# One operand of three VectorE grid operations read from PSUM copies instead of SBUF

**Profile.** One profiled execution on the slowest core, in us unless ns is written; L12 is line 12 of the kernel. 1 busy time (PEld: TensorE's weight loads), 2 busy tenths in 40 slices (PEclk: granted clock), 3 DMA queues, 4 the chain that ended last, 5 costly groups with the idle time before them and its releaser, 6 DMA issues.

```text
span 2677.2 us, 54069 instructions
## 1 busy us (share of the span) xinstructions
PE 1716.8 (64%) x10784; PEld 1433.2 (54%) x10784; DVE 1854.1 (69%) x10669; ACT 1122.6 (42%) x3503; POOL 1891.9 (71%) x1988
## 2 busy tenths in 40 slices
PE   6948586684847668484766848576674857665312
PEld 4737465574736547464654647465564746554212
DVE  2567886768777676877867687776768778674722
ACT  1304445262533526253352625436252533534313
POOL 0037777777777777777777777777777777777776
PEclk8859697777969777796977868687886868776655
DMA  3013333333333333333333333333333333333333
GB/s 127 1 46 114 110 115 109 116 109 115 109 109 115 108 115 110 114 111 109 115 109 114 110 115 109 110 114 109 114 109 115 110 109 111 108 109 111 108 110 97
DMA packets 126577, 286.38 MB, mean 107 GB/s; under 512 B 45448, under 2 KB 60008, under 8 KB 126056
## 3 DMA queue, kind: packets, MB, share of 16 engines
q0 software_dynamic: 95232, 260.17, 32.9%
q1 hardware_dynamic: 30936, 23.46, 2.9%
q10 hardware_dynamic: 144, 0.39, 0.0%
HBM read 277.74 MB, written 2.06 MB: 105 GB/s over the span
## 4 chain that ended last, share of the span: by engine, by line
POOL 47%; issue 21%; DVE 19%; PE 9%; ACT 2%; DMA 1%; DVEq 1%; POOLq 0%; ACTq 0%; SPq 0%
POOL s_ring L445 47%; PE ps L606 7%; DVE s_ring L1466 3%; DVE s_h L1288 2%; DVE s_i L1329 2%; DVE s_s L1318 2%; DMA s_ring<-rows,s_idx 1%; DVE s_bpos L1348 1%; PE ps L895 1%; ACT s_ring L1079 1%; DVE s_best L1343 1%; PE ps L742 1%; ACT s_prob L998 1%; DVE s_stats L1146 1%; PE ps L611 0%
## 5 line engine op out<-in xcount | busy, mean ns | idle before, releaser
L445 POOL DMA_INDIRECT s_ring<-rows,s_idx x1984 | 1891.7, 953 | 775.6 <-issue 602.6
L1079 ACT ACTIVATE s_ring<-s_ring,s_val 126x128 f32<-126x128 f32 x1970 | 597.2, 400 | 180.6 <-DVE s_val L1489 179.6
L1466 DVE CUSTOM_DVE_ANT_0 s_ring<-s_ring,ps 126x128 f32<-126x128 f32 x1970 | 427.9, 281 | 318.7 <-DMA s_ring<-rows,s_idx 266.4
L895 PE MATMUL ps<-s_w_tok,s_ring 126*128 126x126 f32 x1970 | 340.9, 334 | 351.1 <-ACT s_ring L1079 334.7
L895 PEld LDWEIGHTS ps<-s_w_tok,s_ring 126*128 126x128 f32 x1970 | 292.1, 178 | 378.8 <-ACT s_ring L1079 343.1
L606 PE MATMUL ps<-s_w_moe,s_hidT 128*126 128x128 f32 x2048 | 296.6, 292 | 71.2 <-DVEq L1294 53.4
L606 PEld LDWEIGHTS ps<-s_w_moe,s_hidT 128*126 128x126 f32 x2048 | 277.6, 203 | 110.2 <-ACT s_hidT L1033 63.6
L1288 DVE SCALAR_TENSOR_TENSOR s_h<-ps,s_wmoe,s_h 126x128 f32<-126x128 f32 x1024 | 287.5, 343 | 66.5 <-PE ps L606 39.8
L606 PE MATMUL ps<-s_hnTB,s_w_moe 128*128 128x252 f32 x1024 | 295.6, 416 | 0.0
L1033 ACT ACTIVATE s_hidT<-ps 128x504 f32<-128x504 f32 x256 | 148.1, 584 | 272.1 <-PE ps L606 272.1
L606 PEld LDWEIGHTS ps<-s_hnTB,s_w_moe 128*128 128x128 f32 x1024 | 191.9, 208 | 26.0 <-issue 10.4
(11 more groups left out here) (172 smaller groups left out, 2505.8 us busy)
## 6 DMA issues: line engine op xcount, KB each, us to landing
s_single_rows<-rows SPq DMA_DIRECT2D x4032, 1.0 KB
s_ring<-rows,s_idx POOLq DMA_INDIRECT x1984
s_patches<-patches SPq DMA_DIRECT2D x16, 294.0 KB
s_w_moe<-pack_moe SPq DMA_DIRECT2D x1, 4128.0 KB, 16.0
s_moved_rows<-s_ring SPq DMA_DIRECT2D x192, 16.0 KB
out<-s_y SPq DMA_DIRECT2D x32, 63.0 KB
s_moved_rows<-rows SPq DMA_DIRECT2D x92, 1.0 KB
s_h<-txt SPq DMA_DIRECT2D x16, 77.0 KB
```

Of the source, the lines that this page charges most:

```text
L445: pool.indirect_dma_start(ring[:, k % SLOTS, r, :], None, rows, bass.IndirectOffsetOnAxis(ap=idx[:, k // HQ, col:col + 1], axis=0),).then_ ...
L895: last = pe.matmul(ps[0:D, 7, j * S:(j + 1) * S], row_of(k, r)[:, D:2 * D], ident[0:S, 0:S], start=k % HQ == 0 and r == 0, stop=k % HQ == ...
L1079: last = act.activation(row, row, ACT.Copy, scale=val[:, k % 2, r:r + 1])
L1466: dve.tensor_tensor_reduce(out=row, in0=row, in1=qcur[:, k // HQ, :], scale=1.0, scalar=0.0, op0=ALU.mult, op1=ALU.add, accum_out=xd[:, b, ...
```

**Old kernel.**

| what | value |
|---|---|
| time, median of 3 executions | 2676.36 us (2675.38 to 2676.81) |
| the profiled execution's own time, and its span | 2679.06 us, 2677.2 us |
| busy: GpSimd, VectorE, TensorE, ScalarE | 71%, 69%, 64%, 42% |
| gathers (L445), busy in all, idle before them | 1891.7 us, 775.6 us |
| sums (L1337), 32 of 126x512 | 21.8 us, 681 ns each |
| comparisons (L1365), 64 of 126x512 | 41.4 us, 688 ns each |
| products (L1370), 64 of 126x512 | 41.6 us, 691 ns each |
| an operation of 504 columns with one operand in PSUM (L1218) | 683 ns |
| a copy of 126x64 floats in SBUF (L1442) | 283 ns |
| last weight table landed | about 26 us after the start |
| VectorE waiting for gathered rows (L1466) | 266.4 us, 50 times |

**Task.**

```python
qh = (q_tok @ Wq.T + bq).reshape(-1, H, 2, HALF)          # H = 8 heads, HALF = 64
sub_scores = einsum('nhcf,hcef->nhce', qh, keys)          # two halves of 128 keys
s, idx = top_k(sub_scores, 8)
all_scores = (s[:, :, 0, :, None] + s[:, :, 1, None, :]).reshape(-1, H, 64)
all_idx = (idx[:, :, 0, :, None] * 128 + idx[:, :, 1, None, :]).reshape(-1, H, 64)
best_s, best_pos = top_k(all_scores, 8)
indices = take_along_axis(all_idx, best_pos, axis=-1)     # 64 rows for each token
w_down, w_up = w_down_embed[indices], w_up_embed[indices] # gathered from HBM
x = gelu(einsum('nd,nhkd->nhk', q_tok, w_down))
out = einsum('nhk,nhkd->nd', x * softmax(best_s), w_up)
```

**Patch.** Four copies are added, and three grid operations read their copies. The eight best scores of the second half (`s8`) are copied to PSUM ahead of the sums, and the key numbers of both halves (`i8`, from integers to floats) ahead of the comparisons, both for each image. The counting row (`iota`) is copied to PSUM once, after the first pair's piece a, when the table that holds it is loaded. The other operand of each operation and all results stay in SBUF. The tile `ps` has room for the copies in bank 6, behind the queries. The step count of the chain rises by the four added operations of a pair.

```diff
+        s8_ps = ps[0:S, 6, 2 * D:2 * D + KPT].rearrange("p (h k) -> p h k", h=PH)
+        i8_ps = ps[0:S, 6, 2 * D + KPT:2 * D + 3 * KPT].rearrange("p (h t k) -> p h t k", h=PH, t=2)
+        iota_ps = ps[0:S, 6, 2 * D + 3 * KPT:2 * D + 3 * KPT + TOPK]
...
                     grid = [S, PH, TOPK, TOPK]
+                    dve.tensor_copy(s8_ps, s8[:, j, :, 1, :]).then_inc(c.sem, 1)
+                    dve.wait_ge(c.sem, c.after(1))
+                    dve.sem_inc(passed_dve, 1)
                     dve.tensor_tensor(sums[:, :, :, :], s8[:, j, :, 0, :].unsqueeze(3).broadcast_to(grid),
-                                      s8[:, j, :, 1, :].unsqueeze(2).broadcast_to(grid), ALU.add
+                                      s8_ps.unsqueeze(2).broadcast_to(grid), ALU.add
                                       ).then_inc(c.sem, 1)
...
                     dve.wait_ge(sub_read.sem, sub_read.at(pair, 2 * j + 2))
+                    dve.sem_inc(passed_dve, 1)
+                    dve.tensor_copy(i8_ps, i8[:, j, :, :, :]).then_inc(c.sem, 1)
                     for t in range(2):
                         dve.wait_ge(c.sem, c.after(1))
                         dve.tensor_tensor(onehot[t], place[t][:, hs, :].unsqueeze(3).broadcast_to(grid),
-                                          W("pk", "iota").unsqueeze(1).unsqueeze(1).broadcast_to(grid),
+                                          iota_ps.unsqueeze(1).unsqueeze(1).broadcast_to(grid),
                                           ALU.is_equal).then_inc(c.sem, 1)
+                    dve.wait_ge(c.sem, c.after(1))
+                    dve.sem_inc(passed_dve, 1)
                     for t in range(2):
                         dve.wait_ge(c.sem, c.after(1))
-                        dve.tensor_tensor(onehot[t], onehot[t], i8[:, j, :, t, :].unsqueeze(2).broadcast_to(grid),
+                        dve.tensor_tensor(onehot[t], onehot[t], i8_ps[:, :, t, :].unsqueeze(2).broadcast_to(grid),
                                           ALU.mult).then_inc(c.sem, 1)
...
             chains(SCHEDULE["dve"], a=0)
+            dve.wait_ge(loaded["pk"].sem, 16)
+            dve.tensor_copy(iota_ps, W("pk", "iota")).then_inc(consts.sem, 1)
+            dve.wait_ge(consts.sem, N_CONSTS + 1)
             chains(START["dve"], b=0, a=1)
```

More of the change, by code:

```diff
@@ L85, in is_last @@
     return isinstance(pair, int) and pair == PAIRS - 1
-A_STEPS, B_STEPS, E_STEPS = 45, 202, 158
+A_STEPS, B_STEPS, E_STEPS = 45, 206, 158
 E_MAIN = E_STEPS - (QK + 3)
```

**After the run.** Run time stayed within half a per cent, down by 0.45%.

The changed kernel takes 2663.11 us in the median, against 2676.59 us of the kernel before, each the median of six executions. The ratio is 0.9955, with a 95% interval of 0.9942 to 0.9968, so it is faster by about 0.45%. The predicted 2665.3 us lies 2.2 us above the measured time, and the measured time lies within the range of 2662.0 to 2670.5.

The account below looks back on a forecast made before the run. The prediction took GpSimd's back-to-back gathers to set the time: 2676.4 us, less 12 for removed holds, plus 0.9 for copies before the first gather, about 2665. It predicted 2665.3 us, between 2662.0 and 2670.5.

Parts of the forecast that it names:

- That GpSimd sets the time: GpSimd's line: gathers follow one another with only 0.30 us of issue between; idle and busy make 2667 of 2677 us.
- That a gather is held by an operation with two SBUF inputs until it ends: Gathers on GpSimd: a short access at the start waits for the VectorE operation's end, 0.39 us more in the comparisons.
- two rows: Timeline gathers starting 0.18 and 0.19 us into the comparisons, which took 1.34 and 1.33 us, 0.39 more.
- the way to the other side that the prediction named: Long gathers held by VectorE's writes or chance, or copies hold likewise: nothing won, 2677 to 2678 us; same time 0.10.
- The size of the removed time: Gathers' excess over the median, 15 us: 31 delays of 0.39 us give 12 us, taken as removed.
- "a little": Sums holding gathers: expected to add a little to the 12 us, with no size given.
- The single set of sums that it looked at: Sums in the timeline: a gather beginning 0.37 us before them took 0.94 us, meeting no such operation at its start.
- The cost of the copies: Three copies before the first gather, at most about 0.28 us each, add 0.9 us with their waits.
- That the later copies cost nothing: Copies after the first gather fall into VectorE's 266 us of waiting for gathered rows.
- That an operation with a PSUM operand is as long as one without: VectorE's grid operations keep their length, since one with a PSUM operand took 683 ns.

**Why the prediction was right, and where its sizes were off.**

**The cause.** The kernel became faster because 1,984 indirect DMAs, which GpSimd issues one after the other and which set the end, were no longer held up by VectorE. Three VectorE operations on grids of 512 columns (the sums, the comparisons and the products) had read two operands from SBUF and now read one from PSUM. The gathers' busy time fell from 1891.7 to 1876.8 us, with the median of one unchanged at 946 ns, and the time fell by 13.5 us, from 2676.59 to 2663.11. When the copies to PSUM were left in and the sums, comparisons and products read both operands from SBUF again, the kernel took 2677.36 us and the gathers 1892.6 us. With the operands of one of the three put back in SBUF, the kernel took 2671.23 us (comparisons), 2669.11 (products) and 2666.13 (sums). So it is the place of the operand, not the copies or the moved work, that counts.

**That GpSimd sets the time** was right. Over six kernels (before, after, and four that keep the copies and put one operation or all three back on SBUF), the span less the gathers' busy time and less the start of the first gather stayed between 613.3 and 614.2 us.

**That a gather is held by an operation with two SBUF inputs until it ends** was right, and is now shown and not only read from two rows. A gather that is held takes longer than the median of 946 ns. In the kernel before, one that the sums or the comparisons held ended 0.81 to 0.82 us after the end of the operation that held it, wherever in the operation it had started (0.06 to 0.48 us into it). The Trainium skill, "SBUF — State Buffer", section "Who interferes with whom", says that a VectorE instruction with two SBUF inputs contends with a GpSimd instruction that reads SBUF. The section "Summary: rules for kernel authors" of the same page of the Trainium skill says that the one which issues second is blocked until the first finishes. The traces agree on the hold: 31 of 31 gathers that started in the comparisons were held before, none of 31 with one operand in PSUM. The added copies held nothing either: 14 gathers began in the copy of the scores and lost 0.01 us in all, so the way to the other side that the prediction named, copies that hold likewise, did not come about. That the access in question is GpSimd's read of the row numbers is not shown by any run here.

**The size of the removed time** was near, 12 us predicted and 14.9 measured in the traces, but its parts were off in both directions. The prediction took 0.39 us for each of 31 images from two gathers near the end; over the whole trace the 31 gathers held by comparisons lost 0.27 us each, 8.4 us. It gave the sums "a little"; they had held 15 gathers by 0.36 us each, 5.4 us. The single set of sums that it looked at happened to lie between the starts of two gathers. One part was 3.6 us too large and the other too small by up to 5.4. That they nearly cancelled, and that the time came within 2.2 us, is in part luck.

**The cost of the copies** was put at 0.9 us ahead of the first gather. In the trace after, the copy of the scores adds 0.35 us between the last key search and the sums (0.56 us from start to start instead of 0.21), and the copy of the key numbers lengthens the stretch from the last place search to the reduction by 0.07 us (3.04 instead of 2.97). That is about 0.4 us, and the copy of the counting row took another 0.16. It can't be seen in the time: the first gather started at 171.6 us before and at 170.2 after, and between 170.0 and 173.9 us in the four kernels that keep the copies and put operands back in SBUF. The prediction did not allow for this spread.

**That the later copies cost nothing** was right. The pauses between one gather and the next add up to 604.5 us in both traces, so no later gather waited for the copies. VectorE's busy time rose by 7.1 us (1854.1 to 1861.2), and the time that it spends waiting for gathered rows fell from 266.4 to 224.6 us.

**That an operation with a PSUM operand is as long as one without** was right: 686 ns after 681 for the sums, 676 after 688 for the comparisons, 677 after 691 for the products.

**What to carry to other kernels.**

Where GpSimd issues DMAs without a pause, look at the spread of one such instruction, not at its mean: the median times the count, set against the busy time, gives the whole that contention can cost, here 15 us of 1,892, and the timeline tells which VectorE operation runs when a long one starts. A long VectorE operation with two SBUF inputs can be made harmless by a short copy of its smaller operand to PSUM, here 0.21 us for the scores and 0.30 for the key numbers, as long as VectorE has the time to spare. An operation that holds nothing in the trace may only be shielded by the one before it, so change all of a row of such operations together: with only the products put back on two SBUF operands 6.8 us came back, though they had held nothing before.

**What the runs showed of the hardware that was not expected.**

A hold can span several operations. With all operands in SBUF and the copies in place, six gathers took 2.29 to 2.30 us: they began 1.01 to 1.02 us into the comparisons, missed the gap between comparisons and products and were held through both, while others that began at the same place got through after 1.09 us.

The delay runs the other way too. Before the change, in 11 images a gather began within 0.01 us of the second product and was not held; that product took 0.72 to 0.73 us, and at most 0.69 in all other images.

A copy from SBUF to SBUF holds gathers as well, though by little: the copy of `hcur` (0.29 us for 256 columns) held ten gathers by 1.0 us in all before the change. The reduction over 512 columns, with one SBUF input, held none. The trace before could not tell, as all 31 gathers there began within 0.01 us of the start of a reduction; in the changed kernel 20 began 0.13 to 0.55 us into one, and none took more than 0.95 us.
